# Relative attention in units of one head per row group, with the shifted rows fetched from GpSimd's queue

## What was changed

The function `wide_attention` is split, and the relative case becomes `relative_attention`.

- A unit now has one head in each of the four row groups, and these four heads (`4 * hq` to `4 * hq + 3`) are contiguous. Scores and products are issued in two blocks: in each block two scores use two row groups, and two products (`RAW_ORDER`) use the other two. Weighing goes over all four column groups before the second half of the keys.
- Scores have four PSUM banks (one head each), products two, and one bank is shared by both halves of the transposed scores and by all side work. Before the first scores, products and side work go round six banks. `AHEAD` is 5 in place of 6, and `raw` has 4 buffers in place of 3.
- The store stays on SyncE's queue. The fetch is issued by GpSimd, three units ahead of its subtraction.
- VectorE copies product 1 (in the first five units also 3), adds the shifted rows in two halves, and takes the maximum at the end of its iteration, behind the side work. ScalarE copies the other products. The two halves of the query projection stand in two iterations.

The diff, cut to its core (what is left out drops the branches for the causal case):

```diff
-def wide_attention(core, causal):
-
-    if causal:
-        return causal_attention(core)
+def relative_attention(core):
 
     nc, psum = core.nc, core.psum
     H, DH, ROW = 16, 8, 32
     scale = 1.0 / float(np.sqrt(DH))
-    src = core.xn if causal else core.h
-    SCORES, SIDE, TURN, WEIGHED, BACK = 0, 2, 4, 6, 7
-    AHEAD, RAW, REL, W3 = 6, 3, 8, 384
-    BF16 = mybir.dt.bfloat16
-
-    units = []
+    src = core.h
+    SCORES, SIDE, TURN, WEIGHED = 0, 4, 6, 7
+    AHEAD, RAW, REL, W3 = 5, 4, 8, 384
+
+    units = [(b, t, hq) for b in range(BATCH) for t in range(2) for hq in range(4)]
+    N, PER = len(units), len(units) // BATCH
+    last_of = {(b, t): PER * b + 4 * t + 3 for b in range(BATCH) for t in range(2)}
+    FIRST = -AHEAD - 2
+    XL, WL = 2, 3
+    RAW_ORDER = (2, 3, 0, 1)
+    BEFORE = 3
+
+    side = {n: [] for n in range(FIRST, N + 8)}
+    for u in range(N):
+        side[u - AHEAD] += [("r", u, i) for i in range(4)]
     for b in range(BATCH):
+        side[b * PER - AHEAD - 2] += [("q", b, 0)]
+        side[b * PER - AHEAD - 1] += [("q", b, 1)]
+        side[b * PER - 4] += [("k", b, 0)]
+        side[b * PER - 3] += [("k", b, 1)]
+        side[b * PER - 2] += [("v", b, 0)]
         for t in range(2):
-            for rows in range(2):
-                if causal and t == 0:
-                    units.append((b, t, rows, (0, 1, 2, 3), P))
-                else:
-                    units += [(b, t, rows, (2 * i, 2 * i + 1), LEN) for i in range(2)]
-    N, PER = len(units), len(units) // BATCH
-    last_of = {(b, t): max(n for n, u in enumerate(units) if u[:2] == (b, t)) for b in range(BATCH) for t in range(2)}
-    FIRST = -4 if causal else -AHEAD - 1
-    XL, WL = 2, 3
-
-    side = {n: [] for n in range(FIRST, N + 8)}
-    if not causal:
-        for u in range(N):
-            side[u - AHEAD] += [("r", u, i) for i in range(4)]
-    for b in range(BATCH):
-        if causal:
-            side[b * PER - 4] += [("lat", b, 0)]
-            side[b * PER - 3] += [("q", b, 0), ("q", b, 1)]
-            side[b * PER - 2] += [("k", b, 0), ("v", b, 0)]
-        else:
-            side[b * PER - AHEAD - 1] += [("q", b, 0), ("q", b, 1)]
-            side[b * PER - 3] += [("k", b, 0), ("k", b, 1)]
-            side[b * PER - 2] += [("v", b, 0)]
-        for t in range(2):
+            side[last_of[b, t] + WL + 1] += [("back", b, t)]
             side[last_of[b, t] + WL + 2] += [("turn", b, t)]
         side[last_of[b, 1] + WL + 3] += [("out", b, 0)]
-    order = [task for n in range(FIRST, N + 8) for task in side[n]]
+    order, bank_at, earlier, last_in = [], {}, {}, {}
+
+    def place(task, bank):
+        order.append(task)
+        bank_at[task], earlier[task], last_in[bank] = bank, last_in.get(bank), task
+
+    for n in range(FIRST, N + 8):
+        products = [task for task in side[n] if task[0] == "r"]
+        others = [task for task in side[n] if task[0] != "r"]
+        if n == 0:
+            last_early = [last_in[bank] for bank in range(SIDE)]
+        if n < 0:
+            for task in products + others:
+                place(task, len(order) % 6)
+            continue
+        for i in range(2):
+            for task in products[2 * i:2 * i + 2]:
+                place(task, SIDE + task[2] % 2)
+            if 0 <= n - XL < N:
+                place(("probs", n - XL, i), TURN)
+        for task in others:
+            place(task, TURN)
 
     def side_bank(task):
-        return SIDE + order.index(task) % 2
+        return bank_at[task]
+
+    def on_vector(u):
+        return (1, 3) if u < AHEAD else (1,)
+
+    def raw_count(u, j):
+        mine = j in on_vector(u)
+        return sum((i in on_vector(v)) == mine for v in range(u + 1) for i in range(4) if v < u or i <= j)
 
...
         def freed(task):
             kind, i, j = task
             if kind == "r":
-                return (sem("raw_act"), 3 * i + j + 1) if j < 3 else (sem("raw_dve"), i + 1)
-            if kind == "q" or kind == "k" and not causal:
-                return sem(kind + "_kept"), 2 * i + j + 1
-            if kind == "turn":
-                return sem("oT"), 2 * i + j + 1
-            return sem({"lat": "lat", "k": "k_kept", "v": "v_kept", "out": "done"}[kind]), i + 1
+                return sem("raw_dve" if j in on_vector(i) else "raw_act"), raw_count(i, j)
+            if kind == "probs":
+                return sem("probs"), 2 * i + j + 1
+            if kind == "back" or kind == "turn":
+                return sem({"back": "o", "turn": "oT"}[kind]), 2 * i + j + 1
+            if kind == "v" or kind == "out":
+                return sem({"v": "v_kept", "out": "done"}[kind]), i + 1
+            return sem(kind + "_kept"), 2 * i + j + 1
...
             def relative(u, j):
-                b, t, rows, hqs, keys = units[u]
+                b, t, hq = units[u]
                 bank_free(("r", u, j))
                 if j == 0:
                     pe.wait_ge(sem("q_kept"), 2 * b + 2)
-                c, e = divmod(j, 2)
-                r = slice(ROW * (2 * rows + e), ROW * (2 * rows + e) + ROW)
-                pe.matmul(psum[:, side_bank(("r", u, j)), 0:W3], qv[r, b % 2, hqs[c], cols(t, P)],
-                          rS[r, hqs[c], P - P * t:P - P * t + W3], start=True, stop=True).then_inc(sem("product"), 1)
-
-            def open_scores(n):
-                b, t, rows, hqs, keys = units[n]
+                row = ROW * RAW_ORDER[j]
+                pe.matmul(psum[:, side_bank(("r", u, j)), 0:W3], qv[row:row + ROW, b % 2, hq, cols(t, P)],
+                          rS[row:row + ROW, hq, P - P * t:P - P * t + W3], start=True,
+                          stop=True).then_inc(sem("product"), 1)
+
+            def scores_free(n, c):
+                b = units[n][0]
                 if n >= 1:
-                    pe.wait_ge(sem("centred" if causal else "added"), n)
-                if n == last_of.get((b - 1, 1), -1) + 1:
+                    pe.wait_ge(sem("added"), 2 * (n - 1) + c + 1)
+                if n == 0 and c == 0:
+                    for task in last_early:
+                        pe.wait_ge(*freed(task))
+                if n % PER == 0 and c == 0:
                     pe.wait_ge(sem("q_kept"), 2 * b + 2)
-                    pe.wait_ge(sem("k_kept"), b + 1 if causal else 2 * b + 2)
-                if causal:
-                    for e in range(2):
-                        bank = psum[:, SCORES + e, :].rearrange("p (h k) -> p h k", k=keys)[:, :, keys - P:]
-                        pe.matmul(bank, ident16[:, :], over(band[:, :], [0, len(hqs)], [1, P]), start=True,
-                                  stop=False, skip_group_check=True)
+                    pe.wait_ge(sem("k_kept"), 2 * b + 2)
 
             def score(n, c, e):
-                b, t, rows, hqs, keys = units[n]
-                r = slice(ROW * (2 * rows + e), ROW * (2 * rows + e) + ROW)
-                return pe.matmul(psum[:, SCORES + e, cols(c, keys)], qu[r, b % 2, hqs[c], cols(t, P)],
-                                 kS[r, b % 2, 0 if causal else hqs[c], 0:keys], start=not causal, stop=True,
-                                 skip_group_check=True)
+                b, t, hq = units[n]
+                row = ROW * (2 * c + e)
+                return pe.matmul(psum[:, SCORES + 2 * c + e, 0:LEN], qu[row:row + ROW, b % 2, hq, cols(t, P)],
+                                 kS[row:row + ROW, b % 2, hq, :], start=True, stop=True, skip_group_check=True)
+
+            def products(n, u, c):
+                s_on, r_on = 0 <= n < N, 0 <= u < N
+                if s_on:
+                    scores_free(n, c)
+                for e in range(2):
+                    if s_on:
+                        mm = score(n, c, e)
+                    if r_on:
+                        relative(u, 2 * c + e)
+                if s_on:
+                    mm.then_inc(sem("scores"), 1)
 
             def turn_probs(n, i):
                 pe.wait_ge(sem("centred"), n + 1)
-                if n >= 1:
-                    pe.wait_ge(sem("probs"), 2 * n - 1 + i)
+                bank_free(("probs", n, i))
                 for j in range(4):
-                    mm = pe.transpose(psum[:, TURN + i, cols(j, P)], sp[:, n % 3, i, cols(j, P)], ident[:, :])
+                    mm = pe.transpose(psum[:, TURN, cols(j, P)], sp[:, n % 3, i, cols(j, P)], ident[:, :])
                 mm.then_inc(sem("probs_turned"), 1)
 
             def weigh(n):
-                b, t, rows, hqs, keys = units[n]
+                b, t, hq = units[n]
                 pe.wait_ge(sem("probs"), 2 * n + 2)
-                if n == last_of[b, t] + 1 - sum(1 for u in units if u[:2] == (b, t)):
+                if n % 4 == 0:
                     pe.wait_ge(sem("v_kept"), b + 1)
                     if 2 * b + t >= 1:
                         pe.wait_ge(sem("oA"), 2 * b + t)
-                blocks = keys // P
-                for c in range(4):
-                    i, s = divmod(c, blocks)
```

(205 more changed lines are left out.)

69 lines of the change are left out of this document (14 added, 55 removed).

## The program it belongs to

```python
xn = (x - mu) * jax.lax.rsqrt(var + EPS) * gamma + beta
q = heads(xn @ Wq)
k = heads(xn @ Wk)
v = heads(xn @ Wv)
...
r = (r_emb @ Wr).reshape(2 * L - 1, NUM_HEADS, DEPTH).transpose(1, 0, 2)
AC = jnp.einsum('bhld,bhmd->bhlm', q + u_bias[None, :, None, :], k)
BD = jnp.einsum('bhld,hrd->bhlr', q + v_bias[None, :, None, :], r)
score = (AC + _rel_shift(BD)) / jnp.sqrt(jnp.float32(DEPTH))
attn = jax.nn.softmax(score, axis=-1)
out = jnp.einsum('bhlm,bhmd->bhld', attn, v)
out = out.transpose(0, 2, 1, 3).reshape(B, L, D_MODEL)
return out @ Wo + bo
```

## Where the time went without the edit

| what | before |
|---|---|
| time, median of 3 runs (lowest to highest) | 4052.71 us (4042.53 to 4068.53) |
| the profiled execution: its time, its span | 4045.62 us, 4043.8 us |
| mean granted TensorE clock, share of full speed | 0.926 |
| TensorE matmuls busy over the span | 3498.1 us (87%) |
| VectorE, ScalarE, GpSimd busy | 2289.3, 1778.8, 1516.1 us |
| GpSimd's subtraction in this stage (L2203), 64 of them | 121.1 us, 1893 ns each |
| store of a unit's products: size, from issue to landing | 768.0 KB, 4.0 us |
| fetch of a unit's shifted rows: size, from issue to landing | 512.0 KB, 5.1 us |

### Its profile

The page is one execution under the profiler, slowest core; times in us unless marked ns, Lnnn a source line. Parts: engine busy times, 40 slices in busy tenths (PEclk is TensorE's granted clock), DMA queues, the critical chain, the costliest instruction groups (busy, mean ns, idle before and its releaser), DMA issues. The chain is left out here.

```text
span 4043.8 us, 100527 instructions
## 1 busy us (share of the span) xinstructions
PE 3498.1 (87%) x40568; PEld 2060.6 (51%) x40568; DVE 2289.3 (57%) x3850; ACT 1778.8 (44%) x3420; POOL 1516.1 (37%) x2567
## 2 busy tenths in 40 slices
PE   6998777979889799799889889978988988999889
PEld 3443654645545355355545546545654654555534
DVE  4334445747444576477477557747746755456533
ACT  2223222435324465366456446536645643455412
POOL 0000003607200477187277437708726750233200
PEclk8999778989979899999999989989999998799899
DMA  1110001001000111111011111111111100677422
GB/s 59 49 49 33 0 0 30 21 20 25 19 1 1 48 32 29 36 33 32 31 36 33 35 30 33 31 34 33 33 33 32 32 24 23 221 237 228 149 72 67
DMA packets 114579, 198.66 MB, mean 49 GB/s; under 512 B 20080, under 2 KB 77744, under 8 KB 110896
## 3 DMA queue, kind: packets, MB, share of 16 engines
q1 hardware_dynamic: 111184, 190.53, 15.8%
q10 hardware_dynamic: 2928, 1.61, 0.1%
HBM read 89.44 MB, written 51.51 MB: 35 GB/s over the span
## 5 line engine op out<-in xcount | busy, mean ns | idle before, releaser
L1075 PE MATMUL psum<-s_wqkv,s_hT 128*128 128x512 f32 x1344 | 716.8, 624 | 102.6 <-DVE s_hT L1365 88.4
L1318 POOL TENSOR_TENSOR s_cs<-s_cs,s_sn 128x512 f32<-128x512 f32 x448 | 569.2, 1272 | 267.9 <-DVE s_sn L1393 267.9
L1346 POOL TENSOR_TENSOR s_qn<-s_cs,s_rn 128x512 f32<-128x512 f32 x448 | 457.6, 1044 | 0.6
L1388 DVE TENSOR_TENSOR s_cs<-psum,s_tab 128x512 f32<-128x512 f32 x448 | 306.7, 685 | 67.7 <-issue 41.8
L1237 ACT ACTIVATE s_sq<-psum 128x512 f32<-128x512 f32 x448 | 267.5, 597 | 161.9 <-PE psum L1075 160.3
L1313 POOL MEMSET s_kT<- 128x256 f32 (+1 forms) x8 | 2.9, 365 | 836.0 <-POOLq L84 836.0
L1075 PEld LDWEIGHTS psum<-s_wqkv,s_hT 128*128 128x128 f32 x1344 | 215.8, 198 | 185.1 <-DVE s_hT L1365 95.3
L1114 PE MATMUL psum<-s_kT,s_qT 64*32 64x64 f32 (+1 forms) x13312 | 230.9, 232 | 86.2 <-issue 78.4
L1393 DVE TENSOR_TENSOR s_sn<-psum,s_tab 128x512 f32<-128x512 f32 x448 | 305.1, 681 | 0.0
L1398 DVE TENSOR_REDUCE s_ss<-s_sq 128x8 f32<-128x512 f32 x448 | 303.0, 676 | 0.0
L1272 ACT ACTIVATE s_va<-psum 64x256 f32<-64x256 f32 x768 | 288.7, 376 | 14.8 <-PE psum L1075 8.2
(11 more groups left out here) (369 smaller groups left out, 7254.3 us busy)
## 6 DMA issues: line engine op xcount, KB each, us to landing
rel_d<-s_raw SPq DMA_DIRECT2D x64, 768.0 KB, 4.0
s_vb<-s_va SPq DMA_DIRECT2D x576, 65.0 KB, 2.0
s_rel<-rel_d SPq DMA_DIRECT2D x64, 512.0 KB, 5.1
s_cb<-comb_d SPq DMA_DIRECT2D x18, 1024.0 KB, 6.3
s_wqkv<-in_l_wqkv SPq DMA_DIRECT2D x7, 1536.0 KB, 6.5
s_vb<-s_va SPq DMA_DIRECT2D x48, 130.0 KB, 2.3
s_vb<-s_va SPq DMA_DIRECT2D x192, 32.5 KB, 1.8
s_wo<-in_l_wo SPq DMA_DIRECT2D x7, 512.0 KB, 6.9
```

What stands on the lines that cost most here:

```text
L1075: pe.matmul(psum[:, bank, :], hT[:, b % 2, cols(t, P)], wqkv[:, cols(kind * G + g, BANK)], start=True, stop=True).then_inc(sem(name), 1)
L1318: pool.tensor_tensor(cs[:, kind, u % 3, :], cs[:, kind, u % 3, :], sn[:, kind, u % 2, :], ALU.add).then_inc(sem(name), 1)
L1346: pool.tensor_tensor(qn[:, kind, u % 2, :].rearrange("p (h d) -> p h d", h=8), cs[:, kind, u % 3, :].rearrange("p (h d) -> p h d", h=8), o ...
L1388: dve.tensor_tensor(cs[:, kind, u % 3, :].rearrange("p (h d) -> p h d", h=8), x, over(tab[:, t, 2 * kind, :], [0, 8], [1, DH]), ALU.mult)
```

## On the chip

Change in run time: -0.71%.

| what | before | after |
|---|---|---|
| time, median of 12 runs (lowest to highest) | 4053.36 us (4042.53 to 4068.53) | 4026.4 us (4005.49 to 4035.82) |
| ratio, with its 95% interval | 1 | 0.9929 (0.9909 to 0.9948) |
| the profiled execution's span | 4043.8 us | 4016.0 us |
| GpSimd's first memset to the first maximum: the opening | 45.8 us | 27.1 us |
| first to last maximum: the steady part | 349.5 us | 333.9 us |

The kernel became 27 us faster (21 to 37 by the interval). Its stage became 34.3 us shorter in the two profiled executions (18.7 in the opening, 15.6 in the steady part). The spans differ by less, 27.8 us: the stage began 7.3 us later after than before, though no code ahead of it changed, and what follows the last maximum took 226.5 us for 227.3.

A forecast was written before the change was run, and what follows sets the result against it. The prediction took TensorE to set the pace in the relative attention, about 400 us of 4043. It summed 29 (units) + 8 (opening) - 11 (shared bank) + 5 (queries) = 31 us saved, and predicted 4022 us, with 3980 to 4062.

The forecast's parts named there:

- the opening: Start of the relative attention: products filled from six banks instead of two, with one unit less of lead, save about 8 us.
- the steady part: The 64 units of the relative attention: 29 us saved by TensorE, 11 us lost to the shared bank, 5 us back.
- 0.46 us per unit: TensorE in the relative attention: blocks and weighing together save this for each of 64 units, 29 us.
- the two blocks of scores and products: In each unit, four row groups per block: 0.93 us each, 1.86 for 2.18, 0.3 us saved.
- the weighing: In each unit, on four column groups but still with sixteen weight loads: 1.07 us becomes about 0.9.
- all twelve 32-row matmuls of a unit share two row groups: Scores and products of a unit before the change: claimed to use only two row groups, against four after.
- 11 us for one bank: Transposed probabilities and all side work share a bank, so projections wait for an exponential or earlier side task: 11 us lost over eight batches.
- the 5 us: Query projection in the relative attention: its halves spread over two units give 5 us back.
- The fetch from GpSimd's queue: Relative attention: GpSimd's own fetches take the read off the storing queue, which nothing on the path waits for.
- the way to the slower side: Descriptors of a 512 KB fetch keep GpSimd 4 us; kernel ends at 4090 us; slower by over 1%: chance 0.10.

## Looking back

### Why the prediction was right

**The outcome.** The prediction was a kernel at 4022 us with 3980 to 4062 as its range, most likely within 1% of the time before; 4026.4 us was measured, 0.7% faster. That it came so near is in part luck, since two terms missed in opposite directions: the opening gained 18.7 us where 8 were forecast, and the steady part 15.6 where the terms add up to 23.

**The main cause** is twofold, and the two parts are about equal. One is the opening of the stage, from GpSimd's first memset to the first maximum. With the products and side work of the opening put back from six PSUM banks to two, and nothing else, the opening took 43.5 us instead of 27.1, and the kernel 4046.3 us instead of 4026.4 (15 us more by the ratios to the kernel before, 0.9967 and 0.9929). The other part is TensorE's work in the steady part. It fell from 43.31 to 39.86 us per sequence of 8 units, since a unit's scores and products are spread evenly over four row groups and its weighing over four column groups. Putting the products on the row groups of the scores made a sequence 4.34 us longer (47.66 for 43.32 us). Keeping the weighing in one pair of column groups, where each head's values land at another head's place but the work is the same, made it 1.81 us longer (45.13).

**The opening was mis-sized.** The prediction said that six banks and one unit less of lead should save about 8 us. Its own row had 4.51 us for a unit, which leaves some 3.5 for the banks. The opening became 18.7 us shorter, and 16.4 of them came back with two banks. In the opening before, weight loads of products waited 12.1 us until ScalarE had copied an earlier product out of their bank; after it was 1.1, and 8.3 with two banks again. The granted clock moved along: its mean over the opening was 0.60 before, 0.79 after, and 0.60 with two banks. Before, it stood at 0.50, the lower of its two levels, in every 5 us stretch from 3435 to 3490 us; after, the stretches from 3440 to 3455 us show 0.56, 0.76 and 0.92, and only then 0.50 until 3475. How much of the 16.4 us is waiting and how much is the clock, no run separates.

**TensorE's savings were right in sum, not in their parts.** The prediction had 0.46 us per unit (its own terms, 0.32 for the two blocks of scores and products and 0.17 for the weighing, give 0.49). Counted from step to step over eight units, the blocks went from 21.12 to 19.50 us and the weighing with the wait behind it from 8.00 to 6.17: 0.20 and 0.23 per unit, 0.43 together. For the blocks the prediction read a single unit, and such a unit has 1.89 us after for the 1.86 forecast; over eight units they save less. The weighing was undersized: sixteen weight loads were thought to hold it at 0.9 us, and it takes 0.65.

**What the blocks were before was misread.** The prediction said that all twelve 32-row matmuls of a unit share two row groups. There are eight (four scores, four products), and TensorE never issued them together: the products beside a unit's scores were those of the unit six ahead, which stood on the other two row groups. So the first block, four scores and two products, already used all four, and only the two products left over ran with two groups idle. In columns streamed by the fullest group, a unit had 896 before (two scores of 256, then a product of 384) and has 768 now (a product in each block); with products and scores on the same two groups it has 1280. A unit's two blocks took 2.18, 1.89 and 2.61 us in these three cases, in the same order, though not in proportion. The scores also got four banks in place of two, and no run separates that from their rows, but before the change they did not wait for their banks between 3480 and 3720 us. The Trainium skill says in "TensorEngine Tiling (Array Packing)", under Key Properties, that tiles operate independently and can load and multiply in parallel; the experiment on the row groups agrees, with 2.61 us for two blocks on shared row groups and 1.89 on four.

**What was given back was too small.** The prediction allowed 11 us for one bank that holds both the transposed scores and all side work, and took 5 us back for queries spread over two units. TensorE's idle time rose from 1.78 to 3.46 us per sequence, 13 us over eight, and its side work takes 8.28 us for 6.60, again 13 us over eight, where 6 net were forecast. In one sequence a key waits 0.6 us for the output projection and 0.4 for the turned output, transposes wait 0.6 us for a query, and the 5 us did not come: the query still costs 0.8 + 0.6 us where it cost 1.2. Before each piece of side work there are up to 0.4 us of waiting for the exponential. So the weighing, faster by 0.42 us, is worth only 0.23 us per unit on the path. Side work in the two product banks removed those waits but put new ones in front of the products; its sequences at the full clock took 42.7 us for 43.3, and its 4019.6 us can't be told from 4026.4. How much that bank costs as against the best other place stays open.

**The fetch from GpSimd's queue gave nothing,** as predicted. With the fetch back on SyncE's queue the kernel took 4032.0 us (ratio 0.9932 against 0.9929) and the steady part 333.2 us for 333.9. The price feared in the way to the slower side was 4 us of GpSimd per fetch, which no row of the kernel before showed; it is 0.77 us, and GpSimd was busy 20.9 of 43.3 us.

### What to carry to other kernels

- Small heads belong on all row groups at once. Give each block work for four groups, and look at its fullest group: the same matmuls with two groups idle took 2.61 us for 1.89.
- When work for two units overlaps in a loop, find out from the code which units stand beside each other before judging what is idle: here the kernel before already used four row groups in its first block.
- Look at a pipeline's filling by itself. Banks that the steady state needs are free there, and lending them to the first products was worth 16.4 us, as much as the steady part gained net over 64 units (15.6).
- When a step in front of a wait becomes shorter, subtract the wait that it uncovers: here 0.42 us became 0.23.

### What was not expected of the hardware

- The order of these small matmuls over column groups made no difference, but the number of groups in use did. The sixteen weighing matmuls of a unit took 0.65 us going round four groups, 0.66 us with eight on one pair and then eight on the other, and 1.07 us all on one pair.
- A fetch of 512 KB from GpSimd's queue landed after 5.7 us, and the store beside it on SyncE's after 4.6; both on SyncE's queue landed after 5.1 and 4.0 us. The Trainium skill, "Advanced Engine Details and Errata", DGE: Hardware vs Software, puts the first byte of the software path at about 1 us and of the hardware path at about 0.6 us. By these two figures, as an estimate, the path would account for 0.4 of the fetch's 0.6 us, and for nothing of the store's.
- The fetches went out in 9216 packets for 33.56 MB from GpSimd's queue (3.6 KB each). On SyncE's queue the page before has 33,792 packets more than the page after (111,184 less 77,392) for the same 33.56 MB, 1 KB each. The kernel's time did not change with it (ratios 0.9929 and 0.9932).
